# Turning P.V and the normalised rows with the vector engine's 32 by 32 block turn

## The chip, the cores and the metric

The kernel runs on one core of one Trainium2 chip. The metric is device time in microseconds of the whole launch, as the median of several runs; next to it stands one profiled execution, from which all times of single instructions come. PE is the matrix engine, DVE the vector engine, ACT the scalar engine, POOL is GpSimd, SP the engine that issues most transfers. PEld is PE's loading of weights, which overlaps its multiplying.

## What is computed

A post-norm layer on 8 batches of 512 tokens of width 128: causal attention with 16 heads of width 8, a residual and a layernorm, then a mixture of 14 experts of which each token uses two, a residual and a layernorm. The reference, cut to what matters here:

```python
Q, K, V = (split_heads(x @ W.T + b) for W, b in ((Wq, bq), (Wk, bk), (Wv, bv)))
scores = where(causal, einsum('bnqd,bnkd->bnqk', Q, K) / sqrt(128), -inf)
out = einsum('bnqk,bnkd->bnqd', softmax(scores), V)
x = layernorm(x + out.reshape(B, T, 128) @ Wo.T + bo)
...
logits = x @ gate_w.T
p, idx = top_k(softmax(logits), 2)
moe = sum over the two experts of (p / sum(p)) * (gelu(x @ w1 + b1) @ w2 + b2)
x = layernorm(x + clip(x + moe, -100, 100))
```

## The kernel before

Attention takes about two thirds of the time, the experts and the last layernorm the rest. In attention each of the 8 batches is done in four chunks `c` = 0 to 3, one for each group of four heads, and each chunk in ten steps `k` = 0 to 9. All engines run the same loop over (batch, c, k), each with its own list of things to do at a step; semaphores keep them together. The order on an engine is the order in which its `body` names things, so nothing is reordered at run time.

What PE does in a chunk: at every `k` a bank of transposed scores for this chunk (`score_bank`, L826), which ACT turns into probabilities (`exp_bank`, L662) and POOL masks (L556); at odd `k` one of five units of plain scores for the chunk two ahead (`score_unit`, L803 and L811), from which DVE takes negated row maxima (`reduce_unit`, L1071); at `k` = 3 a turn of the maxima of the chunk one ahead (`turn_maxima`, L856), which ACT and DVE split into two bfloat16 rows (L686 and `low_maxima`, L1089) that a transfer puts into the stack `qst`; at `k` = 5, 6 and 8 the product P.V of the chunk before (`pv`, L844). P.V lands in PSUM bank `ps_o` with its four heads at partitions 0, 32, 64 and 96: eight rows of output, then a row that holds the sum of the probabilities, and 512 queries along the free dimension. The maxima are turned through the same bank `ps_o`, so the first part of P.V waits for `low_maxima` and the turn of the maxima waits until the older P.V has been taken out (semaphore `drained["ot"]`).

Queries have to come onto partitions for the division by the row sum. For this ACT copies `ps_o` to `oT_sb` (L701, at `k` = 9), PE turns it in four 128 by 128 pieces back into `ps_o` (`turn_back`, L862, at `k` = 0 of the next chunk), and DVE takes the reciprocal of the sums and multiplies (`normalise`, L1080 and L1083), writing columns of `o_sb`. After the fourth group of a batch PE turns `o_sb` the other way (item "on" at (c, k) = (1, 3), L902), ACT copies it to `onT_sb` with the bias `bv` (L733), and PE multiplies by `Wo` (items "woa" and "wob" at (1, 5) and (1, 7), L906). DVE adds the residual (L1114 and L1116), takes layernorm statistics (L1095, L1101), POOL forms the reciprocal deviation (`reciprocal_spread`, L536 and L539), DVE normalises the rows (L1204) and picks the two experts in seven parts (`top_part`, L1153 to L1177), POOL sends the rows to their experts' regions by indirect transfers (L614). Where in the four chunks these steps stand is set by hand in small tables (`MISC` for PE and ACT, `SHARED_AT`, `STATS_AT`, `AGGR_AT`, `LOGITS_AT`, `LN_AT`, `TOP_AT` for DVE). Part of this work is that of the batch before: in the body of batch b, chunk 1 ends attention of batch b-1, and chunks 2 and 3 hold its layernorm and choice of experts.

The items of `MISC` share one PSUM bank, `ps_m`, and each waits until the one before it was taken out. The gate's weights are folded into `Wo` once, before the first scores (`fold_gate`).

Of the kernel before, what the change touches and what calls it, by code (L numbers as in the profile page):

```python
# [5 lines left out]
ALU = mybir.AluOpType  # L6
# [8 lines left out]
def post_ln_attention_moe(nc, x, xT, WqT, bq, WkT, bk, WvT, bv, WoT, bo, gateT, w1, b1T, w2, b2, out):  # L15
# [11 lines left out]
    B, T, D = x.shape  # L27
    P = 128
# [28 lines left out]
    with ExitStack() as ctx:  # L57
# [3 lines left out]
        def sem(name):  # L61
# [28 lines left out]
        bo_lg = sb("bo_lg", [P, E])  # L90
        bq_sb, bk_sb, bv_sb = (sb(n, [P, 1]) for n in ("bq_sb", "bk_sb", "bv_sb"))
# [16 lines left out]
        oT_sb = sb("oT_sb", [P, T])  # L108
        rz = sb("rz", [P, NQ * 4])
        o_sb = sb("o_sb", [P, T])  # L110
# [71 lines left out]
            pv_filled oT_copied rz_ready  # L182
            gate_loaded gate_means gate_centred w_turned w_turned_out wo_gated gate_folded lg_link
# [20 lines left out]
            (1, 1): "vb", (1, 3): "on", (1, 5): "woa", (1, 7): "wob",  # L204
# [130 lines left out]
        def _(sp):  # L335
# [158 lines left out]
        def _(pool):  # L494
# [46 lines left out]
            def body(b, odd):  # L541
                for c in range(NG):
                    if live(b):
                        n = (b * NG + c) * NBANK
                        for p in range(2):
                            if c == 2 and p == 0 and live(b - 1):
                                reciprocal_spread(b - 1)
# [12 lines left out]
                    if c == 2 and not live(b) and live(b - 1):  # L560
                        reciprocal_spread(b - 1)
                    if c == 2 and live(b):
# [6 lines left out]
                        else:  # L569
                            pool.wait_ge(S["gate_loaded"], 16 * 3)  # L570
# [83 lines left out]
        def _(act):  # L654
# [22 lines left out]
            def body(b, odd):  # L677
                for c in range(NG):
                    for k in range(NBANK):
# [702 lines left out]
```

## Time and profile before

| what | us |
| --- | --- |
| time, median of 3 runs (lowest, highest) | 557.86 (557.26, 558.53) |
| the profiled execution's own time | 556.82 |
| its span, first to last instruction | 555.1 |
| PE busy | 445.3 (80% of the span) |
| DVE busy | 380.3 (69%) |
| ACT busy | 333.2 (60%) |
| POOL busy | 280.4 (51%) |

The profiled execution took 556.82 us, 1.04 us less than the median of the runs; the span leaves out 1.7 us around it. A share of busy time is a mean over stages: attention runs from about 35 us to 384 us of the span, the experts from 403 us to 511 us, the last layernorm after that.

### The profile page before, as it was taken

The numbers are of one execution on the slowest core, as the hardware profiler recorded it, in microseconds if no ns is written. First come the engines' busy times: TensorE is split into PE (matmuls) and PEld (weight loads), VectorE is DVE, ScalarE is ACT, GpSimd is POOL, SyncE is SP. The second block draws the span as 40 slices with busy tenths as digits, with TensorE's granted clock in tenths as the row PEclk, the third lists the DMA queues.
The fourth block names the chain that finished last, engine by engine and source line by source line (L and its number), as shares of the span: only waits on it lengthen the run. The fifth ranks groups of instructions, "written<-read, shape, count | busy, mean of one in ns | idle before, by whom it ended". The sixth has DMA issues, their size and how long they took to land.

```text
span 555.1 us, 12708 instructions
## 1 busy us (share of the span) xinstructions
PE 445.3 (80%) x3701; PEld 286.3 (52%) x3734; DVE 380.3 (69%) x931; ACT 333.2 (60%) x779; POOL 280.4 (51%) x427
## 2 busy tenths in 40 slices
PE   3389899999999989999999989971089988870790
PEld 1145446446445545555555445431079977770790
DVE  4486656976986987886886897745347766651195
ACT  3057676767776777677677666750068866653370
POOL 2012133524734644544553563575537777776184
PEclk9699999999999999999999999996579999995796
DMA  7944953443443334344244222011443333330853
GB/s 127 268 141 145 316 171 92 117 137 102 135 131 122 113 123 148 91 143 144 72 140 142 79 78 69 12 44 48 118 108 98 92 100 96 94 82 22 213 158 83
DMA packets 82499, 65.42 MB, mean 118 GB/s; under 512 B 9206, under 2 KB 77949, under 8 KB 82448
## 3 DMA queue, kind: packets, MB, share of 16 engines
q1 hardware_dynamic: 75344, 55.39, 35.3%
q0 software_dynamic: 4512, 8.54, 4.8%
q10 hardware_dynamic: 2592, 0.87, 0.8%
q8 instruction: 25, 0.41, 0.3%
q14 instruction: 26, 0.21, 0.1%
HBM read 37.41 MB, written 25.85 MB: 114 GB/s over the span
## 4 chain that ended last, share of the span: by engine, by line
PE 56%; DVE 12%; DMA 11%; issue 10%; ACT 5%; POOL 4%; SPq 1%; POOLq 0%; DVEq 0%; ACTq 0%
PE psum L844 14%; PE psum L826 9%; PE psum L803 8%; PE psum L1005 4%; DVE nmax L1071 4%; PE psum L994 4%; PE psum L811 4%; DMA o_dram<-probs,xs 3%; POOL o_dram L623 3%; PE psum L869 2%; DMA xs<-xs_dram 2%; PE psum L862 2%; PE psum L906 2%; PE psum L898 2%; PE psum L876 1%
## 5 line engine op out<-in xcount | busy, mean ns | idle before, releaser
L662 ACT ACTIVATE probs<-psum 128x512 f32<-128x512 f32 x320 | 187.8, 596 | 95.1 <-PE psum L826 89.1
L1071 DVE TENSOR_REDUCE nmax<-psum 128x2 f32<-128x1024 f32 (+3 forms) x224 | 197.2, 910 | 51.4 <-PE psum L811 51.1
L556 POOL TENSOR_SCALAR_AFFINE_SELECT probs<-probs 128x256 f32<-128x256 f32 (+1 forms) x192 | 88.9, 482 | 170.2 <-ACT probs L662 168.6
L803 PE MATMUL psum<-kst,qst 128*128 128x512 bf16 (+2 forms) x510 | 111.0, 303 | 12.2 <-DMA qst<-dq 8.0
L826 PE MATMUL psum<-qst,kst 128*128 128x384 bf16 (+3 forms) x481 | 105.6, 296 | 1.4 <-ACT probs L662 1.1
L623 POOL DMA_INDIRECT o_dram<-probs,xs x77 | 78.3, 1017 | 32.6 <-DVE probs L1288 17.7
L844 PE MATMUL psum<-probs,vst 128*32 128x512 f32 (+3 forms) x1024 | 88.4, 441 | 4.3 <-DVE nmpart L1089 3.2
L811 PE MATMUL psum<-bmask,bident 128*128 128x256 bf16 (+1 forms) x320 | 81.2, 254 | 0.1
L826 PEld LDWEIGHTS psum<-qst,kst 128*128 128x128 bf16 x512 | 42.2, 97 | 69.1 <-issue 32.1
L803 PEld LDWEIGHTS psum<-kst,qst 128*128 128x128 bf16 x512 | 48.2, 99 | 33.6 <-issue 10.2
L763 ACT ACTIVATE hT_sb<-psum,w_cur 128x128 f32<-128x128 f32 x154 | 48.1, 365 | 13.1 <-PE psum L994 12.5
L1295 DVE COPY w_cur<-experts 128x642 f32 x77 | 41.5, 543 | 10.5 <-DVE tile_ei L1277 1.0
L994 PE MATMUL psum<-xsT,w_cur 128*128 128x128 f32 x308 | 48.2, 280 | 0.0
L1005 PE MATMUL psum<-w_cur,hT_sb 128*128 128x128 f32 x308 | 47.7, 278 | 0.4 <-ACT hT_sb L763 0.4
L1288 DVE TENSOR_TENSOR probs<-psum,w_cur 128x128 f32<-128x128 f32 x77 | 22.4, 291 | 32.3 <-PE psum L1005 28.9
L1005 PEld LDWEIGHTS psum<-w_cur,hT_sb 128*128 128x128 f32 x308 | 41.0, 194 | 0.9 <-ACT hT_sb L763 0.9
L994 PEld LDWEIGHTS psum<-xsT,w_cur 128*128 128x128 f32 x308 | 41.2, 195 | 0.1
L984 PE MATMUL psum<-ident,xs 128*128 128x128 f32 x77 | 22.7, 295 | 21.0 <-DMA xs<-xs_dram 19.9
L811 PEld LDWEIGHTS psum<-bmask,bident 128*128 128x128 bf16 x320 | 31.6, 99 | 13.1 <-issue 0.5
L844 PEld LDWEIGHTS psum<-probs,vst 128*32 128x32 f32 x1024 | 22.5, 108 | 24.9 <-issue 17.2
L754 ACT ACTIVATE xsT<-psum 128x128 f32<-128x128 f32 x77 | 21.3, 277 | 22.0 <-PE psum L984 21.8
L777 ACT ACTIVATE probs<-ident,gw 128x128 f32<-128x128 f32 x64 | 19.5, 388 | 21.0 <-PE psum L1024 17.5
(161 smaller groups left out, 568.7 us busy)
## 6 DMA issues: line engine op xcount, KB each, us to landing
kst<-dk SPq DMA_DIRECT2D x64, 128.0 KB, 2.7
qst<-dq SPq DMA_DIRECT2D x32, 256.0 KB, 3.1
xs<-xs_dram SPq DMA_DIRECT2D x77, 66.0 KB, 1.9
probs<-o_dram SPq DMA_DIRECT2D x16, 256.0 KB, 3.5
dk<-k SPq DMA_DIRECT2D x8, 384.0 KB, 2.6
dq<-q SPq DMA_DIRECT2D x8, 384.0 KB, 2.5
xT_sb<-in_xT SPq DMA_DIRECT2D x8, 256.0 KB
dk<-k SPq DMA_DIRECT2D x8, 256.0 KB, 2.5
```

Of the source, the lines that this page charges most:

```text
L556: pool.affine_select(out=view, in_=view, compare_op=ALU.is_ge, fill=0.0, base=0, pattern=[[0, view.shape[1]], [1, P]], channel_multiplier= ...
L623: pool.indirect_dma_start(o_dram, bass.IndirectOffsetOnAxis(xs[:, u, D:D + 1].bitcast(I32), 0), y_sb[:, u, :], None, bounds_check=TOPK * N ...
L662: act.activation(probs[:, c % 2, p, kk * T:(kk + 1) * T], ps_t[:, k % 2, :], ACT.Exp, scale=SCALE).then_inc(S["exp_done"], 1)
L763: last = act.activation(hT_sb[:, u % 2, P * ch:P * ch + P], psum[:, 2 + u % 2, P * ch:P * ch + P], ACT.Gelu, bias=w_cur[:, u % WR, B1_AT + ...
L803: pe.matmul(bank[:, at:at + w], qst[:, c, e, P * i:P * i + P], kst[:, c, h, e, 0:w], start=(at == 0), stop=False, skip_group_check=True)
L811: pe.matmul(diag_blocks, bident[:], bmask[:, 0:diag_blocks.shape[1], :], start=False, stop=True, skip_group_check=True).then_inc(S["s_fill ...
L826: last = pe.matmul(ps_t[:, k % 2, at % T:at % T + w], kst[:, c, g % 2, pair, P * j:P * j + P], qst[:, c, pair, P * j:T], start=True, stop= ...
L844: last = pe.matmul(ps_o[32 * g:32 * g + 32, P * j:T], vst[:, j, 4 * c + g, :], probs[:, c % 2, g // 2, at:at + w], start=(j == 0), stop=(j ...
L994: last = pe.matmul(psum[:, 2 + u % 2, P * ch:P * ch + P], w_cur[:, u % WR, P * ch:P * ch + P], xsT[:, u % 2, :], start=True, stop=True)
L1005: last = pe.matmul(psum[:, 4 + u % 4, 0:D], hT_sb[:, u % 2, P * ch:P * ch + P], w_cur[:, u % WR, W2_AT + P * ch:W2_AT + P * ch + D], start ...
L1071: last = dve.tensor_reduce(o, i, AX.X, ALU.max, negate=True)
L1295: dve.tensor_copy(w_cur[:, u % WR, :], experts[:].rearrange("p e f -> p (e f)")[:, bass.ds(found, WCOLS)]).then_inc(S["w_copied"], 1)
```

## The change

P.V is no longer copied by ACT and turned by PE. DVE's block turn (`transpose` on DVE, printed as STREAM_TRANSPOSE) takes the whole bank `ps_o` of 128 by 512 to `ov` in SBUF: each block of 32 partitions by 32 columns is turned in its place, so that each head's 32 rows come onto the free dimension and 32 queries onto the partitions. DVE takes the reciprocal and multiplies from `ov`. The rows of `o_sb` are kept so that after the fourth group a second block turn of 128 by 512, from SBUF to SBUF, makes `onT_sb`. The order of its partitions is another one than before, so the rows of `Wo` and `bv` are loaded in that order by eight small transfers, and the bias `bv` is no longer added by ACT but folded into `bo` once: this and the folding of the gate's weights move from the start of the kernel into chunk 2 of batch 0 (`fold`, in three parts on PE and DVE). The loads of `Wo` and `bo` move from ACT's queue to SP's. The item "on" leaves `MISC`, and the steps behind it move forward.

```diff
-            (1, 1): "vb", (1, 3): "on", (1, 5): "woa", (1, 7): "wob",
+            (1, 1): "vb", (1, 3): "woa", (1, 5): "wob",
...
-        OT_COPY_AT, OT_AT = 9, 0
+        OT_AT = 0
...
+        FOLD_AT = {0: 0, 3: 1, 6: 2}
...
-        SHARED_AT = {(1, 6): "woa", (1, 8): "wob", (3, 9): "rk"}
+        SHARED_AT = {(1, 4): "woa", (1, 6): "wob", (3, 9): "rk"}
...
-        AGGR_AT = (2, 0)
...
+        AGGR_AT = (1, 8)
...
             def load_weights():
...
+                for g in range(4):
+                    for dst, src in ((wo_sb[32 * g:32 * g + 32, 0:D], WoT), (bv_sb[32 * g:32 * g + 32, :], bv)):
+                        sp.dma_start(dst, src.rearrange("(c g d) n -> g c (d n)", c=NG, g=4)[g]
+                                     ).then_inc(S["wo_loaded"], 16)
...
-                            if c == 2 and p == 0 and live(b - 1):
+                            if c == 1 and p == 1 and live(b - 1):
                                 reciprocal_spread(b - 1)
...
-                        if k == OT_COPY_AT:
...
-                                act.activation(oT_sb[:], ps_o, ACT.Copy).then_inc(S["oT_copied"], 1)
...
-            def turn_back(b, c):
...
             def normalise(b, c):
                 n = b * NG + c
-                dve.wait_ge(filled["ot"], n + 1)
...
+                dve.wait_ge(S["pv_filled"], n + 1)
+                dve.transpose(ov[:].rearrange("p n w -> p (n w)"), ps_o).then_inc(drained["ot"], 1)
+                dve.wait_ge(drained["ot"], n + 1)
+                dve.reciprocal(rz[:].unsqueeze(2), ov[:, :, HD:HD + 1]).then_inc(S["rz_ready"], 1)
                 dve.wait_ge(S["rz_ready"], n + 1)
...
+                dve.tensor_tensor(o_sb[:, :, HD * c:HD * c + HD], ov[:, :, 0:HD],
+                                  rz[:].unsqueeze(2).to_broadcast([P, TB, HD]), ALU.mult).then_inc(S["o_ready"], 1)
+                if c == NG - 1:
...
+                    dve.wait_ge(S["o_ready"], n + 1)
+                    dve.transpose(onT_sb[:], o_sb[:].rearrange("p n w -> p (n w)")).then_inc(drained["on"], 1)
```

`STATS_AT`, `LOGITS_AT`, `LN_AT` and `TOP_AT` are moved forward in the same way: statistics from (1, 7) and (1, 9) to (1, 5) and (1, 7), the rows' layernorm from (2, 3) and (2, 5) to (2, 2) and (2, 3), and the first three of the seven parts of the choice of experts into chunk 2 (before, two).

DVE from the end of chunk 1 into chunk 2, in a batch of the loop. Before (`st` and `mv` are the layernorm's statistics, `y_lg` the logits, `nmax` with 4 columns is the last of the five units of a chunk):

```order
L1071 TENSOR_REDUCE nmax<-psum 128x2 x2
L1095 BN_STATS st<-y 128x6 x2
L1114 TENSOR_TENSOR y_lg<-psum,x_lg 128x28
L1116 TENSOR_TENSOR y<-psum,xbo 128x256
L1061 ISA
L1071 TENSOR_REDUCE nmax<-psum 128x4
L1095 BN_STATS st<-y 128x6 x2
L1080 RECIPROCAL rz<-psum 128x16
L1083 TENSOR_TENSOR o_sb<-psum,rz 128x4x32
L1101 BN_AGGR mv<-st 128x2 x4
L1129 TENSOR_TENSOR y_lg<-y_lg,bo_lg 128x56
```

The same place on DVE now:

```order
L1084 TENSOR_REDUCE nmax<-psum 128x2 x2
L1110 BN_STATS st<-y 128x6 x2
L1116 BN_AGGR mv<-st 128x2 x4
L1144 TENSOR_TENSOR y_lg<-y_lg,bo_lg 128x56
L1074 ISA
L1084 TENSOR_REDUCE nmax<-psum 128x4
L1090 STREAM_TRANSPOSE ov<-psum 128x512
L1092 RECIPROCAL rz<-ov 128x16
L1094 TENSOR_TENSOR o_sb<-ov,rz 128x16x8
```

The statistics now stand ahead of the chunk's last reduction, and the turn of the bank stands behind it.

DVE at the border of chunks 0 and 1, where the fourth group of a batch is finished. Before:

```order
L1071 TENSOR_REDUCE nmax<-psum 128x4
L1080 RECIPROCAL rz<-psum 128x16
L1083 TENSOR_TENSOR o_sb<-psum,rz 128x4x32
L1061 ISA
L1071 TENSOR_REDUCE nmax<-psum 128x2
```

And now:

```order
L1084 TENSOR_REDUCE nmax<-psum 128x4
L1090 STREAM_TRANSPOSE ov<-psum 128x512
L1092 RECIPROCAL rz<-ov 128x16
L1094 TENSOR_TENSOR o_sb<-ov,rz 128x16x8
L1100 STREAM_TRANSPOSE onT_sb<-o_sb 128x512
L1074 ISA
L1084 TENSOR_REDUCE nmax<-psum 128x2
```

Two turns stand ahead of the first reduction of chunk 1.

POOL at the end of attention, where the last batch's statistics meet the sending of the batch before it (`x_even`) and of the last batch (`x_odd`). Before:

```order
L614 DMA xs_dram<-x_even_first,pos 59264x132 x4
L536 TENSOR_SCALAR vpe<-mv 128x4
L539 TENSOR_TENSOR rstd<-vpe,mhalf 128x4
L591 CAST x_odd_first<-slot 128x4
L591 CAST x_odd_second<-slot 128x4
L595 TENSOR_SCALAR slot<-slot 128x8
L614 DMA xs_dram<-x_even_second,pos 59264x132 x4
```

And now:

```order
L627 DMA xs_dram<-x_even_first,pos 59264x132 x2
L549 TENSOR_SCALAR vpe<-mv 128x4
L552 TENSOR_TENSOR rstd<-vpe,mhalf 128x4
L627 DMA xs_dram<-x_even_first,pos 59264x132 x2
L604 CAST x_odd_first<-slot 128x4
L604 CAST x_odd_second<-slot 128x4
L608 TENSOR_SCALAR slot<-slot 128x8
L627 DMA xs_dram<-x_even_second,pos 59264x132 x4
```

Two of the sends that stood ahead of the reciprocal deviation stand behind it.

## Rows read from the trace of the kernel before

**Rows 1.** The page's first part: busy us, share of the span, instructions

```profile
PE 445.3 (80%) x3701; PEld 286.3 (52%) x3734; DVE 380.3 (69%) x931; ACT 333.2 (60%) x779; POOL 280.4 (51%) x427
```

**Rows 2.** Windows, chunks 0 to 3 of batch 3: start:end, length, busy us, clock, DMA

```profile
203.51:214.58 11.07, 10.62 (x86) 5.77 (x87) 7.87 (x18) 8.08 (x15) 2.92 (x7) 1.00 0.37 120
214.58:225.74 11.16, 10.93 (x95) 6.68 (x96) 7.66 (x17) 7.43 (x17) 5.71 (x9) 1.00 0.36 112
225.74:235.70 9.96, 9.03 (x79) 4.62 (x79) 9.81 (x27) 6.83 (x14) 7.06 (x11) 1.00 0.40 121
235.70:246.88 11.18, 10.45 (x94) 5.57 (x94) 9.81 (x22) 8.22 (x16) 6.57 (x13) 1.00 0.42 135
```

**Rows 3.** Timeline of PE, chunks 1 and 3: start, us, instruction, count [idle before]

```profile
217.81 0.66 PE L902 MATMUL psum<-ident,o_sb 128*128 128x128 f32 x4 [0.18 <-ACT x_lg L727]
218.31 0.60 PE L826 MATMUL psum<-qst,kst 128*128 128x256 bf16 x3
...
235.70 0.60 PE L862 MATMUL psum<-ident,oT_sb 128*128 128x128 f32 x4
236.14 0.38 PE L826 MATMUL psum<-qst,kst 128*128 128x512 bf16 x1
...
241.20 1.07 PE L844 MATMUL psum<-probs,vst 128*32 128x512 f32 x8 [0.26 <-DVE nmpart L1089]
```

**Rows 4.** Groups by line and form: count, busy us, mean ns, idle before

```profile
L701 ACT ACTIVATE oT_sb<-psum 128x512 f32<-128x512 f32 x32 | 19.1, 597 | 6.9 <-PE psum L844 5.8
```

**Rows 5.** Timeline of DVE, from the end of chunk 1 to chunk 3

```profile
226.86 0.47 DVE L1095 BATCH_NORM_STATS2 st<-y 128x6 f32<-128x128 f32 x2
227.25 0.24 DVE L1080 RECIPROCAL rz<-psum 128x16 f32<-128x16 f32 x1
...
227.75 0.70 DVE L1101 BATCH_NORM_AGGREGATE mv<-st 128x2 f32<-128x6 f32 x4
...
228.47 1.23 DVE L1071 TENSOR_REDUCE nmax<-psum 128x2 f32<-128x1024 f32 x1
...
234.93 0.58 DVE L1159 TENSOR_TENSOR tm<-tmp,rev 128x56 f32<-128x56 f32 x1
...
239.07 1.40 DVE L1155 TENSOR_TENSOR tmp<-lg,top 128x56 f32<-128x56 f32 x1
...
240.88 0.27 DVE L1089 TENSOR_TENSOR nmpart<-psum,nmpart 16x128 bf16<-16x128 f32 x1
```

**Rows 6.** Groups by line and form: the nearest prices for a turn of 128x512

```profile
L1295 DVE COPY w_cur<-experts 128x642 f32 x77 | 41.5, 543 | 10.5 <-DVE tile_ei L1277 1.0
L1321 DVE TENSOR_SCALAR probs<-psum 128x512 f32<-128x512 f32 x8 | 5.5, 685 | 24.0 <-PE psum L1024 23.9
L1071 DVE TENSOR_REDUCE nmax<-psum 128x2 f32<-128x1024 f32 x64 | 77.5, 1213 | 8.6 <-PE psum L811 8.3
```

**Rows 7.** Single lines, DVE: count, duration in ns min/median/max

```profile
L1155 DVE TENSOR_TENSOR tmp<-lg,top x16: 216/218/1696, 103.7 to 384.8; 128x56 f32<-128x56 f32 x16
```

**Rows 8.** Single lines, DVE, the multiplication of normalise

```profile
L1083 DVE TENSOR_TENSOR o_sb<-psum,rz x32: 291/291/293, 54.8 to 374.5; 128x128 f32<-128x128 f32 x32
```

**Rows 9.** Timeline of POOL in chunk 3

```profile
239.10 1.27 POOL L571 TENSOR_TENSOR xbo<-xb,bo_bc 128x512 f32<-128x512 f32 x1
```

**Rows 10.** Timeline of all engines at the end of attention

```profile
372.91 0.60 ACT L701 ACTIVATE oT_sb<-psum 128x512 f32<-128x512 f32 x1 [3.40 <-PE psum L844]
...
375.04 0.97 POOL L614 DMA_INDIRECT xs_dram<-x_even_first,pos  x1 [0.30 <-issue]
...
376.39 0.75 PE L906 MATMUL psum<-wo_sb,onT_sb 128*128 128x142 f32 x4 [0.78 <-ACT onT_sb L733]
...
380.27 0.22 POOL L536 TENSOR_SCALAR vpe<-mv 128x4 f32<-128x4 f32 x1 [2.98 <-DVE mv L1101]
```

**Rows 11.** Timeline of PE at the border of chunks 2 and 3 of batch 0

```profile
63.24 0.60 PE L862 MATMUL psum<-ident,oT_sb 128*128 128x128 f32 x4 [1.00 <-DMA qst<-nmpart]
```

**Rows 12.** Timeline of SP's queue, one small load at the start

```profile
22.19 0.43 SPq L358 DMA_DIRECT2D bv_sb<-in_bv  x1
```

More of the change, by code:

```diff
@@ L559, in body @@
                             send_rows(b, c, p, odd)
-                    if c == 2 and not live(b) and live(b - 1):
+                    if c == 1 and not live(b) and live(b - 1):
                         reciprocal_spread(b - 1)
@@ L728, in body @@
                                            ).then_inc(drained[item], 1)
-                        if item == "on":
-                            act.wait_ge(filled["on"], ob + 1)
-                            if isinstance(ob, int) and ob == 0:
-                                act.wait_ge(S["weights_loaded"], 16 * 4)
-                            act.activation(onT_sb[:], ps_m, ACT.Identity, bias=bv_sb[:, 0:1]).then_inc(drained["on"], 1)
-            for dst, src in ((gate_sb[:], gateT), (wo_sb[:, 0:D], WoT), (bo_bc[:], bo.to_broadcast([P, D]))):
-                act.dma_start(dst, src).then_inc(S["gate_loaded"], 16)
+            act.dma_start(gate_sb[:], gateT).then_inc(S["gate_loaded"], 16)
             for n in (1, 2, 3):
@@ L856, in turn_maxima @@
                 pe.transpose(ps_o[0:16, 0:P], nmax[:, c, :], ident[:]).then_inc(filled["m"], 1)
-            def turn_back(b, c):
-                n = b * NG + c
-                pe.wait_ge(S["oT_copied"], n + 1)
-                for i in range(NQ):
-                    last = pe.transpose(ps_o[:, P * i:P * i + P], oT_sb[:, P * i:P * i + P], ident[:])
-                last.then_inc(filled["ot"], 1)
             def project(b, name, bank):
@@ L888, in shared @@
                 if item in ("q", "k"):
+                    if item == "k" and isinstance(b, int) and b == 0:
+                        pe.wait_ge(S["bo_folded"], 2)
                     project(ob, item, ps_m)
@@ L898, in shared @@
                         last = pe.matmul(halves[:, n, :], xTv_sb[:, P * i:P * i + P], wv_sb[:], start=True, stop=True)
-                if item == "on":
-                    pe.wait_ge(drained["ot"], NG * (ob + 1))
-                    for i in range(NQ):
-                        last = pe.transpose(ps_m[:, P * i:P * i + P], o_sb[:, P * i:P * i + P], ident[:])
                 if item in ("woa", "wob"):
+                    pe.wait_ge(drained["on"], ob + 1)
                     for n in range(2):
@@ L937, in body @@
                             pv(pb_, pc_, PV_AT[k])
-                        if k == OT_AT and live(ahead(b, c, -2)[0]):
-                            turn_back(*ahead(b, c, -2))
+                        if isinstance(b, int) and (b, c) == (0, 2) and k in FOLD_AT:
+                            fold(FOLD_AT[k])
                         if (c, k) in MISC:
@@ L968, in _ @@
                 take_off(0, "q", n, ps_m)
-            fold_gate()
+            centre_gate()
             batches(pe, body)
@@ L1227, in body @@
                             normalise(*ahead(b, c, -2))
+                        if isinstance(b, int) and (b, c) == (0, 2) and k - 1 in FOLD_AT:
+                            fold(FOLD_AT[k - 1])
                         if (c, k) in SHARED_AT:
```

103 lines of the change are left out of this document (56 added, 47 removed).

## The prediction

> **What bounds the kernel now.** Busy shares come first: PE is busy 80% of the span, DVE 69% [rows 1]. These are means over stages with different limits, so I next cut one batch of attention into its four chunks. In the windows the busy times stand in the order PE, PEld, DVE, ACT, POOL [rows 2]. In chunks 0 and 1 PE is busy 10.62 of 11.07 us and 10.93 of 11.16, DVE only 7.87 and 7.66: PE sets the pace. In chunk 2 it is the other way: DVE 9.81 of 9.96 us, PE 9.03. Chunk 3 is mixed: both near 10 of 11.18. There P.V waits 0.26 us for DVE's low half of the maxima [rows 3], so DVE's list from the end of chunk 1 up to `low_maxima` of chunk 3 is the limit of that half of a batch. ACT is busy 8.22 us at most and POOL 7.06. The clock is granted in full (1.00) in all four. So a us taken from PE counts in chunks 0 and 1, and a us laid on DVE counts from the end of chunk 1 to the middle of chunk 3.
>
> **PE's part.** The four pieces of `turn_back` hold PE from 235.70 until the next multiplication at 236.14, 0.44 us [rows 3], once in every chunk. Item "on" holds it from 217.81 to 218.31, 0.50 us, after a wait of 0.18 for `ps_m` [rows 3]. Per batch 4 x 0.44 + 0.50 + 0.18 = 2.44 us of PE go. Of this 0.44 (chunk 0) and 0.44 + 0.50 + 0.18 = 1.12 (chunk 1) lie where PE is the limit: 1.56 us. The other two turns lie where PE waits for DVE anyway and bring nothing by themselves.
>
> **ACT's part.** 32 copies of 0.597 us go [rows 4], and the eight with the bias. ACT is busy at most 8.22 us of a chunk, so I put this at nothing; its cover is ACT's idle time.
>
> **DVE's price of a turn.** The trace has no block turn. From below: a copy of 128x642 between places in SBUF, 0.54 us. From above: a reduction of 128x1024, 1.21 us, which would be right if every column cost two. Nearest is an operation of 128x512 out of PSUM to SBUF, 0.685 us [rows 6]: same shape, same source; I take 0.69, for the turn in SBUF too.
>
> The Trainium skill, "VectorE: DVE Perf Modes", section on the three transpose paths, gives 311 ns for 128x128 in bfloat16; with the page's 0.96 GHz for 384 more columns that is an estimate of 0.71 us, and the gain below would be some 0.6 us smaller.
>
> **DVE's list.** Now reciprocal and multiplication take 0.50 us up to the next instruction (227.25 to 227.75 [rows 5]). The new chain is turn 0.69, reciprocal 0.25, multiplication 0.21 up to the next one, with some 0.03 for each of the two waits on its own results (in the same rows the reciprocal of 0.24 and the multiplication behind it fill the 0.50): 1.20, so 0.70 more per chunk. Once a batch, in chunk 1, the second turn adds about 0.65.
>
> Chunk 1: DVE's 7.66 us become 7.66 + 0.70 + 0.65, and the statistics that move here from behind the chunk's end, 0.39 (226.86 to 227.25) and 0.72 (227.75 to 228.47 [rows 5]), make it 10.1. PE would need 11.16 - 1.56 = 9.6. DVE ends 0.5 late by busy times, which overlap a little at their ends; I take 0.4. Gain at the end of chunk 1: 1.16 us.
>
> From there to `low_maxima` of chunk 3: now 226.86 to 240.88, 14.02 us [rows 5]. Out go 0.39 + 0.72 = 1.11, in come two normalisations, 1.40: 14.31, so 0.29 of the gain is given back. The parts of the choice of experts that stand ahead of `low_maxima` stay the same ones.
>
> In those 14.02 us lie two stretched operations. A 128x56 operation on two SBUF inputs takes 218 ns in the median but up to 1696 [rows 7]; here one takes 0.58 and one 1.40 [rows 5], the latter in the 1.27 us in which POOL adds `xbo` [rows 9], and both together lose 1.54. The same pieces meet POOL at other moments after the change. POOL's `reciprocal_spread` moves out of chunk 2, so its sends and `xbo` may come earlier against DVE; I put 0.4 us as saved, with ends of 1.5 saved and 0.8 more lost. Per batch: 1.16 - 0.29 + 0.4 = 1.27, call it **1.3 us**. Six batches (1 to 6) run this pattern in full: 7.8.
>
> **The ends.** Batch 7 has the gain of its chunks 0 and 1, about 1.1, and in its last two chunks, which have no score units, some 0.5: 1.6. In chunk 2 of batch 0 DVE now does `fold` and the longer normalisation ahead of `low_maxima`: 0.70 and two copies, about 0.6, at most 0.54 each [rows 6]. `low_maxima` leads to the transfer for which PE already waits 1.00 us at the start of chunk 3 [rows 11]: I take 1.0 lost, 0 if that transfer is held up by other traffic, 2 if PE also waits inside `fold`. SP's list grows by eight net issues of small loads at 0.43 us each [rows 12], 3.4 us, ahead of stacks that PE uses a whole chunk later: nothing, and up to 3.4 us if that cover were gone.
>
> At the end of attention the way from P.V to `Wo` takes 372.91 to 376.39, 3.48 us, with two copies and two turns [rows 10]; the new one takes 0.69 + 0.25 + 0.29 + 0.69 and four handovers, about 2.1: 1.4 sooner. But POOL now waits for the statistics ahead of two sends that stood before that wait, in idle time (2.98 us idle at 380.27 [rows 10]). Each costs 1.27 or so (0.97 and 0.30 idle), 2.5 together, and all later sends queue behind them up to the start of the experts. Net 2.5 - 1.4 = 1.1 lost.
>
> Sum: 7.8 + 1.6 - 1.0 - 1.1 = 7.3 us. The profiled execution's own time, 556.82, becomes 549.5; the median of the runs stood 1.04 higher, so the forecast is **550.6 us**. The experts and the last layernorm are not touched.
>
> **Rivals.** (A, slower) The turn costs 1.21 us, two steps a column. Each 0.1 us more costs 0.2 in chunk 1 and 0.2 on the way to `low_maxima`, six times 0.4 and some 0.6 at both ends, 3.0 us in all. The gain is gone at 0.93; at 1.21 the loss is 0.52 x 30 - 7.3 = 8.3, so 566. For it: no row shows a turn. Against it: the row of the same shape and source, 0.685 us, takes one step a column, if its 512 columns are set beside the 1024 of the dearer row. (B, faster) DVE stops being the limit, because the stretched operations miss POOL and the turn is near its lower bound; then all 2.44 and the 0.26 of waiting go, 2.7 a batch: 16.2 + 1.6 - 2.1 = 15.7, so 542. Against it: DVE has 9.8 us of work in a chunk 2 of 9.96. (C, no change) DVE's new multiplication takes both inputs from SBUF. The old one, with one from PSUM, takes 291 to 293 ns in all 32 cases [rows 8], while the two-SBUF one is stretched when POOL is at work [rows 7]. If it is held 0.25 us per chunk, all four count (chunk 1 is full now), 1.0 per batch, 6.5 with batch 7's first two: 0.8 is left, 557.1, within 0.2%.
>
> The Trainium skill's "GPSIMD Engine Reference", section "Specifications", says the same against this change: GpSimd shares its SBUF interfaces with VectorE, with contention for DVE instructions with two SBUF inputs. The stretched rows agree, and C is what follows here.
>
> **How the numbers follow.** Forecast (about 546 to 555) 0.60, A 0.13, B 0.12, C 0.12, other mishaps 0.03. What can be told from no change is 0.2%, 1.1 us. Faster: 0.60 + 0.12 + a part of C, 0.75; same 0.09; slower 0.16. The range leaves out A and the outer half of B: 542.5 to 558.5.
>
> **What would show it.** A STREAM_TRANSPOSE of 0.65 to 0.72 us; chunks 0 and 1 shorter by 0.4 and 0.8 to 1.1, chunks 2 and 3 together by 0 to 0.4; DVE without idle from chunk 1 to `low_maxima` of chunk 3 and PE waiting there; POOL's two sends behind `vpe` at the end. A turn over 0.9 us, a multiplication well over 291 ns, or chunk 2 longer than before would make it wrong.

## The result and the profile after

The changed kernel takes 567.11 us (median of 8 runs, 565.67 to 567.87) against 557.73 for the kernel before in the same rounds: ratio 1.0171, 95% interval 1.0156 to 1.0185. It is slower by 9.4 us, where 7.3 us less was forecast. The profiled execution has a span of 565.5 us.

The page's first part, after (answers to [rows 1]):

```profile
PE 438.5 (78%) x3544; PEld 270.7 (48%) x3576; DVE 406.3 (72%) x974; ACT 311.2 (55%) x739; POOL 280.5 (50%) x427
```

Single lines of DVE after, duration in ns min/median/max: the turn of the bank, the turn of the rows, the multiplication (answers to [rows 8]):

```profile
L1090 DVE STREAM_TRANSPOSE ov<-psum x32: 699/706/718, 59.1 to 379.7; 128x512 f32<-128x512 f32 x32
...
L1100 DVE STREAM_TRANSPOSE onT_sb<-o_sb x8: 711/711/711, 92.9 to 381.1; 128x512 f32<-128x512 f32 x8
...
L1094 DVE TENSOR_TENSOR o_sb<-ov,rz x32: 291/292/1370, 60.2 to 380.7; 128x128 f32<-128x128 f32 x32
```

The turn costs 0.71 us, where 0.69 was forecast, and the multiplication its old 0.29, or at most 0.37, in all but one of 32. The price was right; the loss comes from elsewhere.

Windows of the same batch, chunks 0 to 3, after, with the columns of [rows 2]:

```profile
209.71:220.78 11.07, 10.54 (x82) 5.25 (x83) 8.72 (x19) 7.50 (x14) 2.96 (x7) 1.00 0.40 121
220.78:231.54 10.76, 10.24 (x86) 5.73 (x87) 9.47 (x25) 6.48 (x15) 4.48 (x7) 1.00 0.37 115
231.54:242.22 10.68, 8.85 (x74) 4.10 (x76) 10.51 (x24) 6.31 (x12) 8.10 (x13) 1.00 0.41 118
242.22:253.21 10.99, 10.12 (x89) 5.14 (x91) 9.62 (x21) 7.50 (x14) 6.67 (x14) 1.00 0.41 132
```

Chunk 0 gained nothing, chunk 1 0.40 us, chunk 2 lost 0.72, chunk 3 gained 0.19: a batch in the middle is about as long as before.

The turns of the maxima on PE (L856 before, L855 after) come once a chunk, at step 3, and mark the pace. Their start times cut each trace into pieces that add up to its span (us; "start" is from the first to the second turn, "batch 0" from there to chunk 3 of batch 0, the end of attention from the last turn to PE's first turn of expert rows):

| piece | before | after |
| --- | --- | --- |
| up to the first turn | 30.24 | 30.20 |
| start | 7.06 | 11.72 |
| batch 0 | 28.49 | 30.25 |
| a batch, mean of batches 1 to 6 | 43.03 | 43.18 |
| batch 7 | 32.18 | 31.69 |
| end of attention | 48.45 | 50.40 |
| experts and last layernorm | 150.42 | 152.18 |

So of 10.5 us between the two spans, 4.7 lie in the start, 1.8 in batch 0, 0.9 in the six batches, 1.95 in the end of attention; batch 7 gives 0.5 back. The last 1.8 lie in code that the change does not touch: over all traces here that piece is between 149.9 and 152.2.

**The start.** Windows of 4 us, after:

```profile
32.00:36.00 4.00, 1.85 (x15) 1.06 (x13) 4.00 (x6) 0.95 (x2) 0.00 (x0) 1.00 1.14 297
36.00:40.00 4.00, 1.88 (x6) 0.79 (x7) 0.21 (x1) 1.09 (x2) 0.00 (x0) 0.72 0.94 284
40.00:44.00 4.00, 3.60 (x19) 1.82 (x18) 1.76 (x3) 2.39 (x6) 0.99 (x2) 0.86 0.01 4
```

PE in that stretch, after:

```profile
38.12 1.04 PE L825 MATMUL psum<-qst,kst 128*128 128x512 bf16 x2 [3.35 <-DMA qst<-nmpart]
```

SP's queue ahead of it, after (the first and the last of the eight loads by quarters, and what stands behind them):

```profile
22.37 0.80 SPq L369 DMA_DIRECT2D wo_sb<-in_WoT  x1
...
27.30 0.63 SPq L369 DMA_DIRECT2D bv_sb<-in_bv  x1
...
28.93 0.43 SPq L373 DMA_DIRECT2D experts<-in_b  x1
29.41 2.18 SPq L390 DMA_DIRECT2D kst<-dk  x2
```

Before, the same load of `b2` and the stacks behind it:

```profile
23.14 0.43 SPq L360 DMA_DIRECT2D experts<-in_b  x1
23.62 2.19 SPq L377 DMA_DIRECT2D kst<-dk  x2
```

A load of a quarter of the partitions holds SP 0.63 us, not the 0.43 of [rows 12]. The load of `b2` and the stacks move 5.8 us back and run just when ACT sends the first maxima rows (31.6 us in both kernels). PE waits 3.35 us for these rows. Its granted clock is 0.72 and 0.86 in the mean of the last two windows: from 38 to 41 us, just after idling, it was 0.50, that is 1.2 GHz.

**Chunks 0 and 1.** PE before, the first half of V (L898) and the second, which waits for ACT's copy of the first:

```profile
213.88 0.65 PE L898 MATMUL psum<-wv_sb,xTv_sb 128*128 128x142 f32 x4
214.58 0.60 PE L862 MATMUL psum<-ident,oT_sb 128*128 128x128 f32 x4
...
215.79 0.75 PE L898 MATMUL psum<-wv_sb,xTv_sb 128*128 128x142 f32 x4
```

The same after:

```profile
220.08 0.65 PE L892 MATMUL psum<-wv_sb,xTv_sb 128*128 128x142 f32 x4
...
221.99 0.75 PE L892 MATMUL psum<-wv_sb,xTv_sb 128*128 128x142 f32 x4 [0.29 <-ACT x_lg L732]
```

From half to half it is 1.91 us in both. PE's turn stood in this gap; without it PE waits there for ACT. So the piece from chunk 0 to 1 is the same sum in both kernels: 7.81 us from the turn of the maxima to V's first half, where no work of PE went, 1.91 between the halves, and 1.03 up to the next turn of the maxima, 10.75 in all.

The piece from chunk 1 to 2 fell from 11.15 to 10.54. In both kernels it ends with PE waiting for DVE's normalisation, before and after:

```profile
227.97 0.27 PE L856 MATMUL psum<-ident,nmax 128*16 128x128 f32 x1 [0.34 <-DVE o_sb L1083]
...
233.56 0.27 PE L855 MATMUL psum<-ident,nmax 128*16 128x128 f32 x1 [0.28 <-DVE ov L1090]
```

**Chunk 2.** DVE after:

```profile
235.07 0.21 DVE L1150 TENSOR_TENSOR lg<-y_lg,rstd 128x56 f32<-128x56 f32 x1
235.20 1.50 DVE L1219 TENSOR_SCALAR x_odd_first<-y,mv,rstd 128x128 f32<-128x128 f32 x2
236.62 0.27 DVE L1104 TENSOR_TENSOR nmpart<-psum,nmpart 16x128 bf16<-16x128 f32 x1
```

PE after, P.V of that chunk:

```profile
237.03 1.07 PE L843 MATMUL psum<-probs,vst 128*32 128x512 f32 x8 [0.99 <-POOL probs L569]
```

Two rows of the layernorm now stand ahead of `low_maxima` and take 0.75 us each, while POOL sends and masks; before, they stood behind it and took 0.34 each. P.V starts when `low_maxima` is done. The wait is put down to POOL, whose masks for this product had ended at 234.65; so it was another releaser; that it was DVE is shown by e2 below.

**The end.** POOL after:

```profile
381.04 0.97 POOL L627 DMA_INDIRECT xs_dram<-x_even_first,pos  x1 [0.30 <-issue]
386.32 0.22 POOL L549 TENSOR_SCALAR vpe<-mv 128x4 f32<-128x4 f32 x1 [4.32 <-DVE mv L1116]
...
387.97 1.11 POOL L627 DMA_INDIRECT xs_dram<-x_even_first,pos  x1 [0.20 <-issue]
389.38 0.99 POOL L627 DMA_INDIRECT xs_dram<-x_even_first,pos  x1 [0.30 <-issue]
```

The two sends stand behind the wait, as forecast: from `vpe` to the last send it is 22.08 us, before 19.56 ([rows 10] show the sends ahead of `vpe`).

### The profile page after: what moved, and what is told of

Its sections match the earlier page's. It is cut to its first block, busy times and chain, and to the rows that moved or that the text cites. A ratio compares the mean times of both kernels' runs of the same rounds, so it can differ in the third digit from the quotient of the medians.

```text
span 565.5 us, 12375 instructions
## 1 busy us (share of the span) xinstructions
PE 438.5 (78%) x3544; PEld 270.7 (48%) x3576; DVE 406.3 (72%) x974; ACT 311.2 (55%) x739; POOL 280.5 (50%) x427
## 4 chain that ended last, share of the span: by engine, by line
PE 43%; DVE 21%; issue 13%; DMA 10%; ACT 5%; POOL 5%; SPq 2%; DVEq 0%; POOLq 0%; ACTq 0%
PE psum L843 10%; PE psum L825 9%; DVE nmax L1084 9%; PE psum L802 5%; PE psum L1007 4%; PE psum L996 4%; POOL o_dram L636 3%; DMA o_dram<-probs,xs 3%; PE psum L861 2%; PE psum L897 2%; PE psum L810 2%; DMA qst<-nmpart 2%; DVE ov L1090 2%; DMA xs<-xs_dram 2%; ACT probs L675 2%
## 5 line engine op out<-in xcount | busy, mean ns | idle before, releaser
L675 ACT ACTIVATE probs<-psum 128x512 f32<-128x512 f32 x320 | 184.7, 596 | 126.2 <-PE psum L825 124.0
L802 PE MATMUL psum<-kst,qst 128*128 128x384 bf16 (+3 forms) x512 | 112.3, 305 | 15.4 <-DMA qst<-dq 10.3
L825 PE MATMUL psum<-qst,kst 128*128 128x384 bf16 (+3 forms) x481 | 107.2, 298 | 9.0 <-DMA qst<-nmpart 4.1
L843 PE MATMUL psum<-probs,vst 128*32 128x512 f32 (+3 forms) x1024 | 88.4, 441 | 10.5 <-POOL probs L569 6.2
```

What stands on the lines that cost most here:

```text
L675: act.activation(probs[:, c % 2, p, kk * T:(kk + 1) * T], ps_t[:, k % 2, :], ACT.Exp, scale=SCALE).then_inc(S["exp_done"], 1)
L802: pe.matmul(bank[:, at:at + w], qst[:, c, e, P * i:P * i + P], kst[:, c, h, e, 0:w], start=(at == 0), stop=False, skip_group_check=True)
L825: last = pe.matmul(ps_t[:, k % 2, at % T:at % T + w], kst[:, c, g % 2, pair, P * j:P * j + P], qst[:, c, pair, P * j:T], start=True, stop= ...
L843: last = pe.matmul(ps_o[32 * g:32 * g + 32, P * j:T], vst[:, j, 4 * c + g, :], probs[:, c % 2, g // 2, at:at + w], start=(j == 0), stop=(j ...
```

## The experiments

Ratios are to the kernel before in the same rounds, with the 95% interval; the changed kernel has 1.0171. All edits are to the changed kernel unless said otherwise. "A batch" is the mean of batches 1 to 6 between turns of the maxima.

**The start, e1_loads_last.** The nine loads go behind those of `b1` and `b2`.

> The changed kernel with the nine small loads of Wo, bv and bo issued behind the loads of b1 and b2 on SP's queue, in place of ahead of them; nothing else. Theory 1 (the small loads push the big load of b2, 8.5 us from issue to landing, onto the time at which ACT's transfer of the first maxima rows runs, and that transfer lands late): the start loses 4.65 us less, so about 562.5 in place of 567.1, and PE's wait of 3.35 us for the rows at 38.1 us of the span falls to near 0 or 2. Theory 2 (the stacks of chunk 2, issued 5.8 us later, are what is late at the start): they stay just as late, so 567.

563.25 us, ratio 1.0102 (1.0072 to 1.0132); the start falls from 11.72 to 8.60. PE's wait:

```profile
37.14 0.60 PE L825 MATMUL psum<-qst,kst 128*128 128x512 bf16 x2 [1.59 <-DMA qst<-nmpart]
```

**The start, e5_b2_late.** The nine loads stay; `b2` goes:

```diff
             def load_weights():
...
-                sp.dma_start(experts[:, :, B2_AT:WCOLS],
...
             def load_experts():
+                sp.dma_start(experts[:, :, B2_AT:WCOLS],
```

> The changed kernel with the load of b2 moved away from the start, to the place where the experts' weights are loaded; the nine small loads stay where the change put them, so the stacks of chunk 2 are issued only one load earlier. Theory 1 (b2's transfer holds up the maxima rows): the same gain as with the small loads put last, 4 to 5 us, 562 to 563. Theory 2 (the stacks are late because nine issues stand ahead of them): at most the one issue of b2 is gained, under 1 us, 566 to 567.

563.49 us, 1.0116 (1.0088 to 1.0145); the start is 7.31:

```profile
34.99 0.61 PE L825 MATMUL psum<-qst,kst 128*128 128x512 bf16 x2 [0.31 <-DMA qst<-nmpart]
```

The stacks are still 5 us late there, and PE hardly waits: the load of `b2` beside the rows is the main cause. Stacks that come late enough cost something too. In e1 `b2` had landed at 29.8 us, but the stacks were issued from 30.57 us on (28.88 in e5), just ahead of the rows at 32.4, and PE still waits 1.59 us.

**Chunk 2, e2_ln_back.**

```diff
-        LOGITS_AT = (2, 2)
-        LN_AT = {(2, 2): (0, 1), (2, 3): (2, 3)}
+        LOGITS_AT = (2, 4)
+        LN_AT = {(2, 3): (0, 1), (2, 5): (2, 3)}
```

> The changed kernel with the logits and the layernorm of the rows at the steps of chunk 2 where the kernel before had them, that is behind DVE's low half of the maxima and not ahead of it. Theory 1 (in chunk 2 PE's P.V waits about 1 us for these low maxima because normalisation of rows stands ahead of them on DVE): the wait of 0.99 us at the start of P.V in chunk 2 goes to under 0.2; if DVE's whole list up to the low maxima of chunk 3 is what limits, the wait comes back there and the time stays within 1 us of 567; if not, 6 batches of up to 0.8 us, 562 to 563. Theory 2 (POOL's masks hold P.V, as the profile's releaser says): the wait stays at 1 us and the time at 567.

576.11 us, 1.0330 (1.0299 to 1.0361): 9 us slower, which neither theory had. The wait of P.V in chunk 2 is gone, and the piece from chunk 2 to 3 falls from 10.75 to 10.42; so DVE, not POOL, released it. But from chunk 3 to 0 it is 12.52 in place of 11.15, in some batches 14.6. DVE there:

```profile
247.90 0.25 DVE L1092 RECIPROCAL rz<-ov 128x16 f32<-128x16 f32 x1
248.19 2.10 DVE L1094 TENSOR_TENSOR o_sb<-ov,rz 128x128 f32<-128x128 f32 x1
250.22 1.21 DVE L1084 TENSOR_REDUCE nmax<-psum 128x2 f32<-128x1024 f32 x1
```

POOL:

```profile
247.86 0.98 POOL L627 DMA_INDIRECT xs_dram<-x_even_second,pos  x1 [0.30 <-issue]
248.86 1.27 POOL L584 TENSOR_TENSOR xbo<-xb,bo_bc 128x512 f32<-128x512 f32 x1
```

PE:

```profile
251.49 0.39 PE L802 MATMUL psum<-kst,qst 128*128 128x384 bf16 x2 [1.91 <-DVE nmax L1084]
...
252.81 1.94 PE L843 MATMUL psum<-probs,vst 128*32 128x512 f32 x8 [0.49 <-DVE nmpart L1104]
```

Windows of 2 us from there:

```profile
250.00:252.00 2.00, 0.51 (x5) 0.38 (x6) 1.93 (x5) 0.79 (x2) 1.80 (x7) 1.00 0.55 186
252.00:254.00 2.00, 1.51 (x11) 0.29 (x9) 1.97 (x5) 0.00 (x0) 0.25 (x1) 0.68 0.39 132
254.00:256.00 2.00, 2.00 (x13) 0.30 (x9) 1.62 (x6) 0.60 (x1) 0.00 (x0) 0.50 0.02 3
```

The new multiplication, both inputs in SBUF, takes 2.10 us in place of 0.29: it starts in POOL's send and ends 0.16 us after POOL's addition. PE waits 1.91 us behind it, and then runs at 0.50 of its clock, 1.2 GHz, so that P.V takes 1.94 in place of 1.07. The multiplication is held like this in four batches, and the clock falls in three of them: the piece from chunk 3 to 0 takes 14.6 us where it falls, 13.06 where it stays at 1.00 after the same wait, and 11.4 where nothing is held.

The Trainium skill, "SBUF — State Buffer", section "SBUF: two separate sides", says that a DVE operation with two SBUF inputs and a GpSimd operation that reads SBUF share a pair of ports, which whichever starts first holds for its whole instruction. The trace agrees in that the multiplication did not end before POOL's addition, which reads two tiles in SBUF (2.10 us for 0.29).

**POOL's place, e3_ln_spread_back.** The same, and `reciprocal_spread` at its old place.

> As the run with logits and layernorm of the rows at their old steps, and POOL's reciprocal deviation too is back at its old place, ahead of the masks of chunk 2 and not in chunk 1. Theory 1 (POOL waits in chunk 1 for statistics up to 4.2 us, its masks and sends then run when DVE normalises rows, which stretches those operations from 0.33 to 0.76 and 0.90 us, and at the end two sends stand behind that wait): the rows' operations come back to about 0.33 us, the end of attention gains 1 to 1.8 us, and each batch up to 1 us more than without this move: 2 to 6 us less than the run with only logits and layernorm moved. Theory 2 (POOL has slack, its place does not matter): the same as that run within 0.5 us.

567.90 us, 1.0189 (1.0162 to 1.0217). That is 8 us less than e2, above the first theory's 2 to 6. The end of attention is 46.64 us (after 50.40; e2 50.92); 2.6 of the 4.3 us less than in e2 lie between `vpe` and the last send. The piece from chunk 2 to 3 falls further, to 9.98. The multiplication is still held to 2.1 us in four batches, and PE waits 1.64 to 2.22 us behind it; its clock stays at 1.00 after two of these waits and falls to 0.50 after the other two.

**Is it that collision? e11_ln_back_xbo_moved.** As e2_ln_back, and POOL's addition of the residual goes to chunk 0 of the next batch:

```diff
-                    if c == 2 and live(b):
...
-                        pool.tensor_tensor(xbo[:], xb[:], ...)
+                            if c == 0 and p == 0 and live(b - 1):
+                                add_residual(b - 1)
```

> The run in which logits and the rows' layernorm stand at their old steps (576.1 us), with POOL's addition of the residual moved from the end of chunk 2 to the middle of chunk 0 of the next batch. Theory 1 (the 9 us which that run lost are DVE's new multiplication from SBUF, stretched from 0.29 to 2.1 us because it meets POOL's send and addition at the start of chunk 3, and all waits behind it): the multiplication comes back to 0.3 us, the interval of chunk 3 from 14.6 to about 11.2, the time to 562 to 567. Theory 2 (the loss is the layernorm of rows standing later on DVE's list): 574 to 577.

564.83 us, 1.0125 (1.0088 to 1.0161). One line of the multiplication:

```profile
L1099 DVE TENSOR_TENSOR o_sb<-ov,rz x32: 291/292/1070, 60.4 to 378.0; 128x128 f32<-128x128 f32 x32
```

In the steady batches it takes 0.34 us at most; a batch takes 42.88 us, less than in both kernels (43.03, 43.18). Of the 13.0 us between the spans of the two traces 11.6 lie in batches 1 to 7: these are the collision, with the half clock behind it.

**The turns with everything else at the old steps, e4_old_places.**

> The changed kernel with only the block turns and the new start; all steps behind them (Wo's two products, statistics, aggregates, logits, layernorm of the rows, choice of experts, POOL's reciprocal deviation) stand at the steps of the kernel before. Theory 1 (the moves forward are what costs in chunks 1 to 3, and the block turns alone are worth PE's 0.5 to 0.7 us of turning the rows in chunk 1, less DVE's 0.7): the steady state is about as before, so only the start's 4.7 + 1.6 us are left: 562 to 565, and no loss at the end of attention. Theory 2 (the moves are needed to make room on DVE behind the turns, and the turns alone lengthen each chunk): 568 to 575.

566.45 us, 1.0160 (1.0136 to 1.0185), 1.5 us above its first theory's range. A batch takes 43.44: the turns alone lose 0.4 against the kernel before, the moves forward give 0.26 back, and what they bring in all batches together is about what they cost at the end of attention (47.29 here, 50.40 after).

The piece from chunk 1 to 2 is 11.08 us here, though item "on" is gone as in the changed kernel. PE waits longer for DVE at its end, and on DVE the second pair of statistics stands between the last reduction and the turn, as before the change:

```profile
234.89 0.47 DVE L1110 BATCH_NORM_STATS2 st<-y 128x6 f32<-128x128 f32 x2
235.29 0.70 DVE L1090 STREAM_TRANSPOSE ov<-psum 128x512 f32<-128x512 f32 x1
...
236.13 0.27 PE L855 MATMUL psum<-ident,nmax 128*16 128x128 f32 x1 [0.63 <-DVE ov L1090]
```

So this piece became shorter only with the steps moved forward.

**Was PE the limit? e10_before_one_turn,** an edit of the kernel before:

```diff
-                for i in range(NQ):
-                    last = pe.transpose(ps_o[:, P * i:P * i + P], oT_sb[:, P * i:P * i + P], ident[:])
-                last.then_inc(filled["ot"], 1)
+                pe.transpose(ps_o[:, 0:P], oT_sb[:, 0:P], ident[:]).then_inc(filled["ot"], 1)
```

> The kernel before, with PE turning only the first 128 of the 512 queries back (one piece in place of four) and DVE using that piece for all four tiles; ACT's copy and every wait stay, the outputs of attention are those of the first 128 queries. It takes 0.33 us of PE out of the start of every chunk. Theory 1 (in chunks 0 and 1 PE's turning fills time in which it would wait for ACT's exponentials): no more than 0.1 us a batch, 557 to 558, and PE's waits for ACT at the start of chunks 0 and 1 grow by about 0.3 us. Theory 2 (the forecast's premise that PE is the limit there): 2 x 0.33 in each of 7.5 batches, 5 us, 552 to 553.

556.51 us, 0.9971 (0.9956 to 0.9986), a little below the first theory's range, and not the 552 to 553 of the forecast's premise. A batch is 42.92 in place of 43.03, though 1.3 us of PE are gone from it; the pieces from chunk 0 to 1 and 1 to 2 stay at 10.75 and 11.15. PE:

```profile
213.03 0.65 PE L896 MATMUL psum<-wv_sb,xTv_sb 128*128 128x142 f32 x4
...
213.73 0.27 PE L861 MATMUL psum<-ident,oT_sb 128*128 128x128 f32 x1
...
214.94 0.75 PE L896 MATMUL psum<-wv_sb,xTv_sb 128*128 128x142 f32 x4 [0.18 <-ACT x_lg L727]
```

1.91 us again between V's halves. At the end of the next piece PE's wait for DVE grows from 0.34 to 0.50 us.

**More work on DVE, e7_dve_fill01 and e8_dve_fill23.**

```diff
+                if (c + 2) % NG in (0, 1):
+                    dve.transpose(ov2[:], ps_o)
```

> The changed kernel with a second block turn of the same bank into a buffer that nobody reads, ahead of the first, in chunks 0 and 1 alone: 0.7 us more on DVE per chunk there. Theory 1 (ACT and PE share the limit in chunk 0, DVE's list from the end of chunk 1 on is the limit): the one of chunk 0 is hidden mostly, the one of chunk 1 half, 0 to 0.7 us a batch, 567 to 572. Theory 2 (DVE is the limit through all four chunks since the change): 1.4 us a batch, 577.

> The same second turn, in chunks 2 and 3 alone. Theory 1 (DVE's list is the limit from the end of chunk 1 to the low maxima of chunk 3): both count in full, 1.4 us in each of 7 batches, 576 to 577. Theory 2 (PE's own work or ACT limits the second half of a batch too since the change): 0.7 us or less a batch, 567 to 572.

572.09 us (1.0255, 1.0232 to 1.0278): a batch grows by 0.41 us of the 1.41 added, so in chunks 0 and 1 DVE has room for most of it. In chunks 2 and 3 it has none: 590.61 us (1.0580, 1.0549 to 1.0612), a batch grows by 2.72. That is more than the work added, because the delayed multiplication of chunk 3 meets POOL there (1.8 to 2.1 us in five batches).

**V's halves, e9_v_early.** `"va"` at (0, 8), `"vb"` at (1, 0).

> The changed kernel with the two halves of the V projection one step earlier on PE (the first half at step 8 of chunk 0, the second at step 0 of chunk 1); nothing else. Theory 1 (in the stretch from chunk 0 to chunk 1 the chain from the first half over ACT's copy to the second half sets the pace, 1.26 us both before and after the change, and PE's turning only filled it): the interval between the turns of the maxima of chunks 1 and 2, 10.75 us in both kernels, falls by 0.3 to 0.45 us, 2 to 3 us in all if the next limit does not take it, 564 to 567. Theory 2 (that interval is set by PE's own work, or by ACT's exponentials): it stays at 10.75, 567.

568.93 us, 1.0199 (1.0176 to 1.0222): worse. The piece from chunk 0 to 1 is 10.82 and the next 10.75 (10.54 after). V's first half stands 0.88 us sooner behind the turn of the maxima, but from half to half it is 2.01 us and from the second half to the next turn 1.89 in place of 1.03: moving both halves by a step moves PE's wait and does not free it.

**The start and the end mended, e12_start_fixed; all at once, e13_all.** In both the nine loads stand between the stores of k and the stacks of chunk 3, and the folding in chunk 1 of batch 0.

> The changed kernel with three repairs: the nine small loads are issued behind the stacks of chunk 2 and the stores of k on SP's queue, the folding of the gate's weights and biases stands in chunk 1 of batch 0 (where DVE has no normalisation) in place of chunk 2, and POOL's reciprocal deviation of the last batch stands behind the two sends again, at its old place, while it stays in chunk 1 in all other batches. Theory 1 (the start costs 4.65, the folding in chunk 2 of batch 0 1.6, the two sends 2.5 us): 567.1 - 8.7 = 558.4, and 558 to 560. Theory 2 (the time lost at these places is taken up by other waits behind them): 563 or more, as with the loads alone.

> All of these together on the changed kernel: the three repairs of the start and the end, V's halves one step earlier, logits and rows' layernorm behind the low maxima of chunk 2, and POOL's addition of the residual in chunk 0 of the next batch. Theory 1 (each cause is apart from the others): 558.4 less 2 to 3 for V and 0 to 3 for the layernorm of rows, 552 to 556, below both kernels. Theory 2 (a common limit, DVE's list or the exponentials, holds a batch at 43.4 us whatever stands around it): 557 to 560.

563.84 (1.0118, 1.0088 to 1.0148) and 561.07 (1.0062, 1.0042 to 1.0081). The start is 7.03 and 7.05, as before the change, and from `vpe` to the last send it is 19.86 and 19.82; but batch 0 takes 34.9 and 34.0 us. In e12 the loads delay the stacks of chunk 3 (PE waits 1.81 us), the folding makes PE wait 1.05 and 1.87, and its clock falls to 0.50. So e12 ends in its second theory's range and e13 above both of its own: what was mended in one place was lost in the next one, by my choice of place.

**With better places, e14_mended, e15_mended_tops, e16_mended_tops_vb, e17_before_xbo_tops.** The loads stand in SP's idle time in chunk 1 of batch 0; V stays where it was, but for e16. The first change below is in e14, e15 and e16, the second in e15 and e16. e17 is an edit of the kernel before, with PE's turns; it has the same steps for the last four parts of `TOP_AT`, the third part at (3, 1) in place of (3, 0), and POOL's addition moved as in the other three:

```diff
-        FOLD_AT = {0: 0, 3: 1, 6: 2}
+        FOLD_AT = {1: 0, 5: 1, 8: 2}
...
-        TOP_AT = {(2, 4): (0,), (2, 6): (1,), (2, 8): (2,), (3, 1): (3,), (3, 2): (4,), (3, 4): (5,), (3, 6): (6,)}
+        TOP_AT = {(2, 4): (0,), (2, 6): (1,), (2, 8): (2,), (3, 3): (3,), (3, 4): (4,), (3, 5): (5,), (3, 7): (6,)}
```

> The changed kernel with the nine small loads issued in SP's idle time in chunk 1 of batch 0, the three parts of the folding at steps 1, 5 and 8 of chunk 2 of batch 0 in place of 0, 3 and 6, logits and rows' layernorm back at their old steps, POOL's addition of the residual in chunk 0 of the next batch, and the last reciprocal deviation behind the two sends. Theory 1 (start 4.65, folding 1.3 to 1.6, sends 2.5 and 0.3 us in each of six batches are apart from each other): 567.1 - 10.5 = 556 to 558, about the kernel before. Theory 2 (chunk 2 of batch 0 is longer because of the normalisation's 0.7 us, not of the folding): 1.5 us more, 558 to 560.

> The same, and the last four parts of the choice of experts stand behind the low maxima of chunk 3 on DVE (steps 3, 4, 5 and 7 of chunk 3 in place of 1, 2, 4 and 6). Theory 1 (DVE's list up to these low maxima sets the second half of a batch; PE waits 0.4 to 0.6 us there and DVE idles 1.2 us behind): the wait goes, 0.4 to 0.6 us in each of 7 batches, 3 to 4 us less than the run without it. Theory 2 (the next thing late, the masks or the exponentials, comes right behind): under 1 us.

> The same as the run with the choice of experts moved, and the second half of V and the two products with Wo one step later in chunk 1, so that PE does a bank of scores while ACT copies the first half of V. Theory 1 (PE's 0.5 us of waiting for ACT between V's halves is the limit of that stretch since the turn left it): 0.2 to 0.4 us a batch, 2 to 3 us less. Theory 2 (ACT's exponentials set that stretch): the same within 1 us, or longer, as when V's halves stood earlier.

> The kernel before, with PE's turns, and with two of these moves: POOL's addition of the residual in chunk 0 of the next batch, and all but the first two parts of the choice of experts later (the last four at steps 3, 4, 5 and 7 of chunk 3). Theory 1 (these moves help either kernel, since both have DVE's list to the low maxima of chunk 3 as limit): 3 to 5 us less than the kernel before, 553 to 554, and then the block turn has to beat that. Theory 2 (before, the list of DVE was not the limit of the second half; PE's turns were): within 1 us of the kernel before.

| run | us | ratio (95%) | start | batch 0 | a batch | batch 7 | end of attention |
| --- | --- | --- | --- | --- | --- | --- | --- |
| e14 | 555.62 | 0.9953 (0.9936 to 0.9971) | 7.04 | 29.29 | 42.88 | 31.58 | 46.97 |
| e15 | 552.31 | 0.9886 (0.9866 to 0.9905) | 7.04 | 29.29 | 42.43 | 30.83 | 47.07 |
| e16 | 554.98 | 0.9924 (0.9896 to 0.9952) | 7.04 | 28.86 | 42.81 | 31.46 | 48.36 |
| e17 | 553.65 | 0.9916 (0.9893 to 0.9940) | 7.06 | 28.11 | 42.81 | 30.32 | 49.71 |

e14 beats the kernel before: the same turns, without the mishaps. It also holds the move of POOL's addition, which no run gave to the kernel before by itself, so how much of this belongs to the turns is not shown. In e15 the four parts ahead of `low_maxima` of chunk 3 have moved behind it, and 0.45 us a batch goes. P.V's wait there, in e14:

```profile
241.28 1.06 PE L853 MATMUL psum<-probs,vst 128*32 128x512 f32 x8 [0.60 <-DVE nmpart L1114]
```

is absent from the same place in e15. e16 moves V's second half, Wo and the statistics one step later and loses 0.38 a batch. The piece from chunk 0 to 1 does fall there, to 10.53, because the turn of the maxima comes 0.80 us behind V's second half in place of 1.03; but the piece from chunk 1 to 2 grows from 10.54 to 11.14, with PE waiting 0.94 us for DVE's turn at its end. e17 shows that most of this is not the block turn's merit: the same two moves bring the old kernel to 0.9916. The intervals of e15 and e17 overlap, though each of e15's four runs (551.74 to 552.75) lies below each of e17's (553.27 to 554.98). In the traces a batch with the block turn is 0.38 us shorter (-0.61 from chunk 1 to 2, +0.37 from 2 to 3, -0.13 from 3 to 0) and batch 0 1.2 us longer.

## Why the prediction was wrong

- **"Lie where PE is the limit: 1.56 us."** This step failed first. A PE that is 96% busy over a chunk still has waits that a removed piece merely uncovers. From chunk 0 to 1 it is 10.75 us before and after, and with three quarters of the turn removed (e10): V's second half stands 1.91 us behind the first in all three, right behind ACT's copy. From chunk 1 to 2 it fell from 11.15 to 10.54, which looks like the 0.68 reckoned for item "on" but is not: without "on" and with the later steps at their old places it is 11.08 (e4). That piece ends in a wait for DVE's normalisation, and the 0.61 came with the steps moved forward; the part of it that can be read is 0.39 us of statistics that no longer stand ahead of the normalisation. How the rest divides is not shown. The sum had a slip besides: chunk 0's 0.44 was set against chunk 1's length (11.16 - 1.56 = 9.6); with chunk 1's own 1.12 PE needs 10.04, level with DVE's 10.1.
- **"Eight net issues ... nothing, and up to 3.4 us".** I looked at the stacks, which had cover, and not at the load of `b2`, which went with them and met the maxima rows. Measured 4.7 us: 3.35 of waiting, the rest with PE at half clock from 38 to 41 us. e5 shows that `b2`'s load is the main cause, e1 that stacks beside the rows cost as well. The loads hold SP 0.63 us or more each, not 0.43.
- **DVE's list: "0.29 of the gain is given back", "0.4 us as saved".** I followed it to `low_maxima` of chunk 3 alone. The one of chunk 2 has P.V behind it too, and the rows moved ahead of it met POOL: the piece from chunk 2 to 3 grew by 0.71. e2, with the rows behind `low_maxima`, took 0.33 of that away, and e3, with POOL's reciprocal deviation at its old place too, all of it (9.98). By pieces a batch changed by 0, -0.61, +0.71 and +0.06, so that 1.3 us gained became 0.15 lost; batch 7 brought 0.5 and not 1.6.
- **"DVE's price of a turn", 0.69.** Right: 0.706 and 0.711. So rival A's 1.21 did not happen, and that its 566 lies near the result is luck. The prediction's estimate of 0.71 us was worked out from figures of the Trainium skill, "VectorE: DVE Perf Modes", section on the three transpose paths. The trace agrees with that estimate (0.706 and 0.711).
- **Rival C** did not happen in this kernel, with one multiplication of 32 held. But its mechanism is real and dearer than I put it: 1.8 us, not 0.25, once a neighbour moves (e2, e3, e8). e11 shows it by taking the collision away.
- **Batch 0: "I take 1.0 lost", 0 to 2.** 1.8 measured. PE waits 1.31 us for DVE inside the folding, both after the change and in e11; with the folding's parts further apart that wait is gone, and batch 0 takes 29.29 (e14) in place of 29.99 (e11).
- **The end: 2.5 - 1.4 = 1.1 lost.** The mechanism was right, the size too small: 1.95 measured. From `vpe` to the last send it is 2.5 more, as forecast; from the end of the last P.V to `Wo` it is 2.36 in place of 3.53 us, 1.2 less and not 1.4; from `Wo` to `vpe`, which the sum left out, it is 0.5 more (4.34 for 3.88). With the sends back at their place (e12) the end takes 47.47, 1.0 less than before the change.

What stays open is why experts and layernorm, untouched, took 150.3 to 152.2 us in the traces with the block turn and 149.9 to 150.5 in the three without.

## What to carry to other kernels

A busy share near 100% does not make an engine the limit; look at the gap in which the removed piece stands, and at what ends that gap (here an ACT copy, which let PE go on 1.91 us after the item ahead, with or without the piece). When loads are added to a queue, follow every transfer behind them to what runs at that moment, not to its own user alone. When an operation of DVE with two inputs in SBUF moves, list what POOL does at its new moment: the same turns gave 576 us in e2 and 565 in e11, by the place of one addition on POOL.

## What the runs showed of the hardware

- DVE's block turn of 128x512 took 0.70 to 0.72 us out of PSUM (32 times) and 0.71 from SBUF to SBUF (8 times).
- A multiplication of 128x128 with both inputs in SBUF went from 0.29 to 2.10 us when it met a send and an addition on POOL (e2, e3); with one input from PSUM it took 0.29 in all 32 cases [rows 8].
- A wait of PE can cost more than its length. 3.35 us without work were followed by a granted clock of 0.50 from 38 to 41 us (the start). In e2 and e3 waits of 1.64 to 2.22 us were followed by 0.50 in five cases of eight and by 1.00 in three, two waits of 1.91 us falling on either side; so the length of the wait alone does not tell which.
- A load of 32 partitions held SP 0.63 to 0.80 us in the changed kernel, one of 128 partitions 0.43 to 0.44.
